# Context loaded by column quarters: keys turned on VectorE, float32 scores, context sums on four row strips

## The chip, the cores and the metric

The kernel runs on one core of a Trainium2 chip. Times are device microseconds of one execution. TensorE, VectorE, ScalarE, GpSimd and SyncE run their own instruction lists and meet at semaphores; ScalarE and SyncE start DMA transfers. In the profile they are PE (PEld for loads of stationary operands), DVE, ACT, POOL and SP (SPq for its DMA queue).

## The reference

A gated cross-attention block, then a gated feed-forward layer. x has 8 batches of 100 rows of 2048 values, the context 8 batches of 722 keys of 2048 values. The keys serve as values too. All is float32.

```
a = einsum('bqd,bkd->bqk', layernorm(x), ctx)        # 100 x 722 scores a batch, K = 2048
c = einsum('bqk,bkd->bqd', softmax(a), ctx)          # 100 x 2048, K = 722
x = x + tanh(g_xattn) * c
w = (unpack6(qweight) - zero_point) * scale          # 2048 x 2048 from packed 6-bit values
x = x + tanh(g_ffn) * (einsum('bsk,nk->bsn', layernorm(x), w) + bias)
```

## The kernel before

B = 8 batches, R = 100 rows, D = 2048 in CH = 16 chunks of 128, K = 722 keys. The context of a batch lies in `raw` as six tiles of up to 128 keys x 2048 columns, double-buffered over batches (`load_ctx`, L290; the first two batches in pieces of 512 and 1024 columns, L333).

Scores need the contraction (the 2048 columns) on the partitions, so keys and queries are turned by TensorE against an identity (`turn`, L1001). For each of 2 key groups x 16 chunks, three transposes put 361 keys into a PSUM bank; ScalarE copies them to `khi`, rounded to float32r (`keys_hi`, L547); VectorE subtracts that from the bank for the remainder `klo` (`keys_lo`, L903); then TensorE makes three float32r products: query high and low parts with `khi` (L1047), query high part with `klo` (L1049). Transposes run three fills ahead of products.

After the scores VectorE finds the row maximum (L754), ScalarE the exponential with its sum (L580). TensorE turns the probabilities E in two fills of three blocks (`probs`), ScalarE and VectorE split them into `ph` high and low.

Context sums (`attend`, L1085 and L1098): keys are on the partitions as loaded. Of the first five key tiles (three in the last batch), ScalarE makes a rounded copy `vhi` (L558) and GpSimd the remainder `vlo` (L492), in three slots; each such tile is 3 passes x 4 column quarters of 512, float32r products of 100 columns of weights. A tile not so split is multiplied in float32 (L1098, tile 5 with pT in all eight batches). Each quarter adds up in a bank of its own (`pv`; two of them are S0). VectorE then adds the result to x (`residual`, L775) and takes the second norm's statistics (L723).

The order of work is written out by hand. TensorE's list is scores(i+1), with the probabilities of batch i turned at its end, then attend(i), with the queries of batch i+2 turned near its end. VectorE's is residual(i-1), the keys of i+1 with statistics between, the probabilities' low halves, the maximum, second-norm statistics. SP issues, in order for each later batch b: x, the stored x1 of b-3, normalized rows of b-4, then each context tile of b once tile's readers in b-2 are done (`used`), with a load of x for the residual between.

The feed-forward part follows attend(7): unpacked weights and rows are turned on TensorE (L1124, L1001) and multiplied in f16 (L1157). The last 32 rows run as four products on four 32-column strips of the array at once (`multiply_tail`, L1170, with `tile_position`).

## Time and profile before

| | us |
|---|---|
| runs, median of 2 | 594.03 (587.98 and 600.08) |
| profiled execution | 582.5 |
| its span on the core | 580.7 |
| busy: PE / PEld | 569.3 / 410.8 |
| busy: DVE / ACT / POOL | 359.0 / 287.6 / 212.5 |
| DMA moved | 113.68 MB, mean 196 GB/s |

Busy time is summed over the span. Matmul records overlap their neighbours, so the time that one takes from TensorE is read as the pitch of a row of equal ones, not its duration.

### The profile page before, as it was taken

How to read it: one execution, taken by the hardware profiler on the slowest of the kernel's cores; microseconds unless marked ns; L12 is line 12 of the kernel's file. 1: busy time of each engine (PE TensorE's matmuls, PEld its weight loads, DVE VectorE, ACT ScalarE, POOL GpSimd, SP SyncE). 2: the span in 40 equal slices, each digit the busy share in tenths (PEclk: the TensorE clock that was granted, in tenths of full speed). 3: DMA queues.
4: the chain of work that ended last, by engine and by line, in shares of the span. 5: the costliest groups of instructions: out<-in, count | busy, mean ns of one | idle time of the engine just before them, and what ended most of it. 6: DMA issues, size and time to landing. Idle time of an engine off the chain costs nothing.

```text
span 580.7 us, 8745 instructions
## 1 busy us (share of the span) xinstructions
PE 569.3 (98%) x3454; PEld 410.8 (71%) x3454; DVE 359.0 (62%) x684; ACT 287.6 (50%) x451; POOL 212.5 (37%) x187
## 2 busy tenths in 40 slices
PE   6989999999999999999999999999999999999997
PEld 6979969968968968977987986655554444444445
DVE  5577717827836836745754773965949556636443
ACT  3667566568567666675775757445332211210000
POOL 3046187169159349339429619801000000000000
PEclk8999999999999999999999999999999999999999
DMA  7998759236838838737747575768626999995321
GB/s 240 274 320 231 208 172 319 67 106 223 258 111 255 246 81 271 265 94 256 253 126 273 192 266 191 257 262 313 200 88 194 201 157 222 166 133 156 87 55 41
DMA packets 40882, 113.68 MB, mean 196 GB/s; under 512 B 19640, under 2 KB 19896, under 8 KB 32226
## 3 DMA queue, kind: packets, MB, share of 16 engines
q1 hardware_dynamic: 24092, 108.12, 59.8%
q10 hardware_dynamic: 16750, 5.01, 8.7%
q8 instruction: 27, 0.44, 0.3%
q14 instruction: 13, 0.11, 0.1%
HBM read 89.26 MB, written 19.66 MB: 188 GB/s over the span
## 4 chain that ended last, share of the span: by engine, by line
PE 86%; DVE 6%; DMA 4%; ACT 1%; issue 1%; POOL 0%; SPq 0%
PE S L1157 18%; PE S L1047 13%; PE T L1001 9%; PE pv L1157 8%; PE pv L1085 8%; PE S L1085 8%; PE S L1049 7%; PE pv L1001 6%; DMA raw<-in_ctx 3%; PE pv L1098 3%; PE S L1098 3%; DVE xres L775 3%; PE T L1124 1%; DMA xa<-in_x 1%; DVE qT L893 1%
## 5 line engine op out<-in xcount | busy, mean ns | idle before, releaser
L492 POOL TENSOR_TENSOR vlo<-raw,vhi 128x2048 fp32r<-128x2048 f32 (+1 forms) x38 | 174.2, 4617 | 54.9 <-ACT vhi L558 54.9
L1047 PE MATMUL S<-khi,qT 128*100 128x362 f32 x512 | 141.8, 358 | 0.0
L1049 PE MATMUL S<-klo,qT 128*100 128x362 f32 x256 | 85.3, 333 | 0.3
L903 DVE TENSOR_TENSOR klo<-T,khi 128x361 fp32r<-128x361 f32 x128 | 66.1, 529 | 24.6 <-ACT khi L547 23.8
L903 DVE TENSOR_TENSOR klo<-pv,khi 128x361 fp32r<-128x361 f32 x128 | 65.3, 527 | 22.7 <-ACT khi L547 21.8
L547 ACT ACTIVATE khi<-T 128x361 fp32r<-128x361 f32 x128 | 58.6, 474 | 34.3 <-PE T L1001 34.1
L558 ACT ACTIVATE vhi<-raw 128x2048 fp32r<-128x2048 f32 (+1 forms) x38 | 71.9, 1908 | 6.9 <-PE S L1085 6.9
L547 ACT ACTIVATE khi<-pv 128x361 fp32r<-128x361 f32 x128 | 58.4, 476 | 28.7 <-PE pv L1001 28.5
L1157 PE MATMUL S<-raw 128*128 128x512 f16 x320 | 71.7, 379 | 0.0
L1047 PEld LDWEIGHTS S<-khi,qT 128*100 128x100 f32 x512 | 68.0, 168 | 0.0
L1001 PE MATMUL T<-ident,raw 128*128 128x128 f32 (+1 forms) x416 | 64.5, 270 | 1.4 <-DMA raw<-in_ctx 1.3
L1001 PE MATMUL pv<-ident,raw 128*128 128x128 f32 (+1 forms) x384 | 60.1, 268 | 0.3 <-DVE qT L893 0.3
L1001 PEld LDWEIGHTS T<-ident,raw 128*128 128x128 f32 (+1 forms) x416 | 53.6, 146 | 6.3 <-DMA raw<-in_ctx 1.7
L893 DVE TENSOR_TENSOR qT<-T,qT 128x400 fp32r<-128x400 f32 x28 | 14.8, 570 | 68.2 <-ACT qT L538 68.2
L1157 PEld LDWEIGHTS S<-raw 128*128 128x128 f16 x320 | 31.0, 98 | 36.4 <-issue 1.1
L1001 PEld LDWEIGHTS pv<-ident,raw 128*128 128x128 f32 (+1 forms) x384 | 49.4, 141 | 3.5 <-DVE qT L893 0.5
L1085 PE MATMUL pv<-vhi,ph 128*100 128x512 f32 (+1 forms) x152 | 49.8, 400 | 0.0
L1085 PE MATMUL S<-vhi,ph 128*100 128x512 f32 (+1 forms) x152 | 48.6, 392 | 0.0
L471 POOL TENSOR_SCALAR ln<-mr 100x1 f32<-100x1 f32 x16 | 4.1, 259 | 115.8 <-DVE mr L731 115.3
L627 ACT ACTIVATE xa<-raw 128x2048 f16<-128x2048 f16 x8 | 15.3, 1910 | 61.9 <-DVE raw L835 39.9
L1049 PEld LDWEIGHTS S<-klo,qT 128*100 128x100 f32 x256 | 42.2, 165 | 4.7 <-DVE klo L903 3.9
L1157 PE MATMUL pv<-raw 128*128 128x512 f16 x192 | 42.6, 379 | 0.0
(129 smaller groups left out, 744.5 us busy)
## 6 DMA issues: line engine op xcount, KB each, us to landing
raw<-in_ctx SPq DMA_DIRECT2D x24, 1024.0 KB, 9.0
raw<-in_L_ffn_qweight SPq DMA_DIRECT2D x16, 768.0 KB, 9.2
raw<-in_ctx SPq DMA_DIRECT2D x12, 840.0 KB, 8.8
rows_scratch<-xres SPq DMA_DIRECT2D x8, 800.4 KB
xres<-in_x SPq DMA_DIRECT2D x8, 800.0 KB
x_scratch<-xres SPq DMA_DIRECT2D x8, 800.0 KB
raw<-in_ctx SPq DMA_DIRECT2D x12, 512.0 KB, 12.3
late<-x_scratch SPq DMA_DIRECT2D x24, 256.0 KB, 8.4
```

Of the source, the lines that this page charges most:

```text
L492: pool.tensor_tensor(vlo[0:r, k, :], raw[0:r, b % 2, t, 0:D], vhi[0:r, k, :].bitcast(F32), ALU.subtract).then_inc(s_vlo, 1)
L547: act.activation(khi[:, (b * 2 * CH + f) % RING, 0:GW], T[k][:, 0:GW], ACT.Copy).then_inc(s_khi, 1)
L558: act.activation(vhi[0:ROWS[t], n % PAIRS, :], raw[0:ROWS[t], b % 2, t, 0:D], ACT.Copy).then_inc(s_vhi, 1)
L775: dve.scalar_tensor_tensor(out=piece, in0=pv[n][0:R, :], scalar=soft[0:R, i % 2, 3:4], in1=piece, op0=ALU.mult, op1=ALU.add).then_inc(s_x1, 1)
L893: dve.tensor_tensor(qT[:, 1, 4 * f:4 * f + 4, :], T[k][:, 0:4 * R].rearrange("p (c r) -> p c r", r=R), qT[:, 0, 4 * f:4 * f + 4, :].bitcas ...
L903: dve.tensor_tensor(klo[:, slot, 0:GW], T[k][:, 0:GW], khi[:, slot, 0:GW].bitcast(F32), ALU.subtract).then_inc(s_free[k], 1)
L1001: last = pe.transpose(dst(T[k]), src, ident[0:n, 0:n])
L1047: pe.matmul(into[0:R, g, 0:MW], qT[:, h, c, :], khi[:, slot, :], start=(c == 0 and h == 0), stop=False)
L1049: last = pe.matmul(into[0:R, g, 0:MW], qT[:, 0, c, :], klo[:, slot, :], start=False, stop=(c == CH - 1))
L1085: last = pe.matmul(pv[n][0:R, :], ph[0:r, p, t, :], v[0:r, k, n * 512:(n + 1) * 512], start=(first and a == 0), stop=(final and a == 2))
L1098: last = pe.matmul(pv[n][0:R, :], p, raw[0:r, b % 2, t, n * 512:(n + 1) * 512], start=first, stop=final)
L1157: last = pe.matmul(ACC[(j + k) % NA][0:r, cols], xT[m][:, h, c, :], WT[nb % 2][:, c, cols], start=(c == 0 and h == 0), stop=(c == CH - 1 a ...
```

## The change

Context tile t (128 keys) is no longer a block of 128 partitions x 2048 columns. Four transfers bring column quarter g (512 columns) of its keys to partitions 32g to 32g+31, as four blocks of 32 keys side by side. So a partition quarter holds every key's quarter of columns. VectorE transposes 32x32 blocks of this straight from SBUF to SBUF with a column step of 16, which leaves the contraction on all 128 partitions in the order 16p + c; one instruction turns 12 blocks of keys x 2 chunks (768 columns) into a ring of five slots, `rT`. Queries are turned with the same step and kept in float32 alone. A step of scores is two float32 products on that slot. There are no key transposes on TensorE, no `khi` and `klo`.

Context sums take blocks of 32 keys: 23 blocks x 3 passes x 4 quarters, where quarter g uses rows 32g to 32g+31 of the array and adds into bank g. All of the context is split into `vhi` and `vlo`, in units of two blocks with five slots. ScalarE makes every `vhi`; GpSimd makes nine of twelve `vlo` units, VectorE three (five in the last batch). The probabilities are turned once per block of 32 at four places, so that each partition quarter holds the block that it multiplies; five fills, spread over the scores of the next batch.

```diff
+    UNITS = -(-NBLK // 2)          # NBLK = 23 blocks of 32 keys, 12 units
+    SLOTS = 5
+    ON_VECTOR = [{7, 9, 11}] * LAST + [{1, 3, 5, 9, 11}]
+    PAIRS = [(12 * g, 12, c, 2) for g in range(2) for c in range(0, CH, 2)]
+    STEPS = [[(0, 4, c, min(6, CH - c)) for c in range(0, CH, 6)] + [(4, 8, c, min(3, CH - c)) for c in range(0, CH, 3)]
+             + PAIRS[CH // 2:]] + [PAIRS] * LAST
...
             def load_ctx(b, t):
-                sp.dma_start(raw[0:ROWS[t], b % 2, t, 0:D], ctx_in[b, FIRST[t]:FIRST[t] + ROWS[t], :]).then_inc(s_raw[b % 2][t], 16)
+                whole = 4 if t < NT - 1 else NBLK - 1 - 4 * (NT - 1)
+                first, last = P * t, P * t + 32 * whole
+                for g in (0, 2, 1, 3):
+                    sp.dma_start(tile_at(b, t)[32 * g:32 * g + 32, 0:whole * W].rearrange("i (k e) -> i k e", k=whole),
+                                 ctx_in[b, first:last, g * W:(g + 1) * W].rearrange("(k i) e -> i k e", i=32)).then_inc(s_raw[b % 2][t], 16)
...
             def used(b, t):
+                for u in (2 * t, 2 * t + 1):
+                    lo_made(sp, b, u)
+                sp.wait_ge(s_keys, BASE[b] + (FIRST_HALF[b] if t < HALF else len(STEPS[b])))
...
             for i in range(LAST):                                   # ScalarE
+                for f in range(PF):
+                    probs(i, f)
+                    if i >= 2 and f == 2:
+                        ln2_norm(i - 2)
                 exps(i + 1)
+                context_hi(i, 5)
                 if i + 2 < B:
                     ln1_norm(i + 2)
+                    contexts_hi(i, range(6, 10))
+                    queries(i + 2, (0, 1))
+                    contexts_hi(i, range(10, UNITS))
+                    queries(i + 2, (2, 3))
+                    contexts_hi(i + 1, range(SLOTS))
...
+            def context_lo(b, u):                                   # VectorE
+                k, n, keys = unit_at(b, u)
+                dve.wait_ge(s_vhi, b * UNITS + u + 1)
+                dve.tensor_tensor(vlo[:, k, 0:n], keys, vhi[:, k, 0:n].bitcast(F32), ALU.subtract).then_inc(s_vlo[1], 1)
...
+            def keys_turned(b, steps, between={}):
+                for s in steps:
+                    first, blocks, c, n = STEPS[b][s]
+                    step = BASE[b] + s
+                    if c == 0:
+                        for t in range(first // 4, (first + blocks) // 4):
+                            landed(dve, b, t)
+                    if step >= RING:
+                        dve.wait_ge(s_scored, step - RING + 1)
+                    at = first % (4 * HALF) * W
+                    keys = raw[:, b % 2, first // (4 * HALF), at:at + blocks * W].rearrange("p (k j c) -> p c k j", j=32, c=CH)
+                    dve.transpose(rT[:, step % RING, 0:n * blocks * 32], keys[:, c:c + n]).then_inc(s_keys, 1)
+                    if s in between:
+                        between[s]()
...
             for i in range(LAST):
                 if i >= 1:
                     residual(i - 1)
+                hooks = {6 + 2 * f: lambda f=f: probs_lo(i, f) for f in range(PF)}
                 if i + 2 < B:
+                    hooks |= pieces_of(i + 2, 9, 2)
...
+                keys_turned(i + 1, range(RING, len(PAIRS)), hooks)
                 row_max(i + 1)
                 if i >= 1:
                     ln2_stats(i - 1)
                 coef(i + 1)
                 if i + 2 < B:
+                    for u in sorted(ON_VECTOR[i]):
+                        context_lo(i, u)
+                    keys_turned(i + 2, range(RING))
...
             def queries(b, fills=range(4)):                         # TensorE
+                    pe.wait_ge(s_q, b + NCH)
+                    turn("q", b, f, [(at(j, R), xa[0:R, 4 * f + j:D:CH], R) for j in range(4)])
             def scores(b, between={}):
...
+                for s, (first, blocks, c, n) in enumerate(STEPS[b]):
+                    if s in between:
+                        between[s]()
+                    step = BASE[b] + s
+                    pe.wait_ge(s_keys, step + 1)
...
+                    for e in range(n):
+                        last = pe.matmul(into[0:R, g, begin:begin + width], qT[:, c + e, :],
+                                         rT[:, step % RING, e * blocks * 32:e * blocks * 32 + width],
+                                         start=(c + e == 0), stop=(c + e == CH - 1))
+                    last.then_inc(s_scored, 1)
...
             def attend(b, between={}):
+                for block in range(NBLK):
...
+                    if h == 0:
+                        lo_made(pe, b, u)
+                    k = (b * UNITS + u) % SLOTS
+                    for a, (p, v) in enumerate(((0, vhi), (0, vlo), (1, vhi))):
+                        for g in range(Q):
+                            if block == 0 and a == 0 and b >= 1:
+                                pe.wait_ge(s_x1, (b - 1) * NCH + g + 1)
+                            last = pe.matmul(pv[g][0:R, :], ph[32 * g:32 * g + r, p, (block - g) % NBLK, :],
+                                             v[32 * g:32 * g + r, k, h * W:(h + 1) * W],
+                                             start=(block == 0 and a == 0), stop=(final and a == 2), tile_position=(32 * g, 0))
...
             for i in range(LAST):
-                scores(i + 1, {2 * CH: lambda: probs(i)})
+                scores(i + 1, {5 + 2 * f: lambda f=f: probs(i, f) for f in range(PF)})
                 if i + 2 < B:
-                    attend(i, {4: lambda: queries(i + 2, (0, 1)), 5: lambda: queries(i + 2, (2, 3))})
+                    attend(i, {11: lambda: queries(i + 2, (0, 1)), 15: lambda: queries(i + 2, (2, 3))})
```

In the last two context sums, the rest of VectorE's list (weight unpacking, the feed-forward rows' low halves, the residual in two halves) is interleaved with the low halves of context by hand.

## Rows read from the trace of the kernel before

**Rows 1.** Windows by stage: length, busy us (instructions), clock, DMA share, GB/s.
```profile
12.30:36.00 23.70, 22.37 (x158) 21.19 (x157) 16.14 (x32) 15.94 (x29) 0.00 (x0) 0.94 1.02 294
...
217.40:263.00 45.60, 45.53 (x285) 37.96 (x284) 27.62 (x56) 30.71 (x50) 26.89 (x22) 1.00 0.64 203
...
350.70:386.50 35.80, 35.80 (x196) 22.76 (x195) 24.15 (x35) 22.46 (x26) 25.10 (x16) 1.00 0.69 246
386.50:442.00 55.50, 54.05 (x354) 31.66 (x353) 39.77 (x72) 18.53 (x28) 3.29 (x12) 1.00 0.55 179
```

**Rows 2.** The page's chain that ended last, by engine.
```profile
PE 86%; DVE 6%; DMA 4%; ACT 1%; issue 1%; POOL 0%; SPq 0%
```

**Rows 3.** Windows of one steady batch: scores, then context sums.
```profile
222.80:249.20 26.40, 26.33 (x191) 24.46 (x190) 20.44 (x41) 18.88 (x36) 16.15 (x14) 1.00 0.78 245
249.20:268.30 19.10, 19.10 (x94) 13.46 (x93) 7.12 (x16) 11.77 (x16) 10.64 (x8) 1.00 0.45 148
```

**Rows 4.** Chain in order of time: start, us, engine, tile, line, count.
```profile
76.10 0.46 PE S L1085 x2
...
77.49 1.72 PE pv L1098 x4
...
86.26 2.72 DVE xres L775 x4
...
171.83 0.69 PE T L1001 x8
...
340.45 0.53 PE T L1001 x6
...
358.53 0.96 PE T L1001 x8
...
362.27 0.91 PE T L1124 x16
...
431.95 2.03 PE T L1001 x16
...
480.23 1.84 PE S L1170 x32
```

**Rows 5.** Groups by shape on TensorE: busy us, mean ns of one, idle before.
```profile
L1085 PEld LDWEIGHTS S<-vhi,ph 128*100 128x100 f32 x120 | 19.7, 164 | 7.9
...
L1098 PE MATMUL pv<-raw,pT 105*100 105x512 f32 x32 | 15.0, 591 | 0.0
...
L1180 PEld LDWEIGHTS S<-parts_hi,fold_r 128*32 128x32 f32 x2 | 0.2, 110 | 0.2
```

**Rows 6.** Groups by shape on VectorE.
```profile
L832 DVE TENSOR_SCALAR raw<-raw 128x512 uint16<-128x512 uint16 x48 | 26.1, 593 | 0.0
...
L881 DVE TENSOR_TENSOR late<-late 128x512 f32<-128x512 f32 x23 | 15.9, 692 | 0.8
...
L893 DVE TENSOR_TENSOR qT<-T,qT 128x400 fp32r<-128x400 f32 x28 | 14.8, 570 | 68.2 <-ACT qT L538 68.2
...
L754 DVE TENSOR_REDUCE soft<-S 100x1 f32<-100x722 f32 x6 | 5.5, 910 | 2.6 <-PE S L1049 2.6
...
L747 DVE TENSOR_SCALAR xa<-xa,mr 100x2048 f32<-100x2048 f32 x1 | 1.3, 1276 | 0.0
```

**Rows 7.** Groups by shape: context split on GpSimd and ScalarE.
```profile
L492 POOL TENSOR_TENSOR vlo<-raw,vhi 128x2048 fp32r<-128x2048 f32 x30 | 137.5, 4610 | 50.5 <-ACT vhi L558 50.5
...
L558 ACT ACTIVATE vhi<-raw 128x2048 fp32r<-128x2048 f32 x30 | 56.7, 1908 | 6.5 <-PE S L1085 6.5
```

**Rows 8.** Window in the start: length, busy us, clock, DMA share, GB/s.
```profile
16.00:20.00 4.00, 4.00 (x32) 3.81 (x31) 2.63 (x6) 2.31 (x6) 0.00 (x0) 1.00 1.04 325
```

**Rows 9.** DMA issues by line: count, KB each, median us to landing.
```profile
raw<-in_ctx SPq DMA_DIRECT2D x24, 1024.0 KB, 9.0
...
xa<-rows_scratch SPq DMA_DIRECT2D x1, 256.1 KB, 7.3
```

**Rows 10.** SP's issues in order of time: start, us, line, count.
```profile
2.30 6.40 SPq L333 DMA_DIRECT2D raw<-in_ctx  x12
```

More of the change, by code:

```diff
@@ L347, in _ @@
                     rows_out(b - 4)
-                for t in range(3):
+                for t in range(HALF):
                     used(b - 2, t)
@@ L352, in _ @@
                     next_xres(b - 2)
-                for t in (3, 5, 4):
+                for t in range(HALF, NT):
                     used(b - 2, t)
@@ L502, in _ @@
             rstd(0, 1)
-            pool.wait_ge(s_q, NCH + 1)
-            for t in range(PAIRS):
-                context_lo(0, t)
+            contexts_lo(0, range(SLOTS))
             for i in range(B):
@@ L510, in _ @@
                     rstd(1, i - 1)
-                for t in range(PAIRS, halved(i)):
-                    context_lo(i, t)
+                contexts_lo(i, range(SLOTS, UNITS))
                 if i >= 1 and i != LAST - 1:
@@ L517, in _ @@
                 if i < LAST:
-                    for t in range(PAIRS):
-                        context_lo(i + 1, t)
+                    contexts_lo(i + 1, range(SLOTS))
             for m in (1, 2):
@@ L767, in coef, with residual @@
                 dve.tensor_scalar(soft[0:R, b % 2, 3:4], soft[0:R, b % 2, 2:3], tg[0:R, 0:1], None, ALU.mult).then_inc(s_coef, 1)
-            def residual(i):
+            def residual(i, pieces=range(NCH)):
                 dve.wait_ge(s_xres[i % 2], 16 * (i // 2) + 16)
                 dve.wait_ge(s_coef, i + 1)
-                for n in range(NCH):
+                for n in pieces:
                     dve.wait_ge(s_pv, i * NCH + n + 1)
@@ L1050, in scores @@
-                last.then_inc(s_scores, 1)
-            def probs(b):
+                if b >= 2:
+                    pe.wait_ge(s_exp, b)
+                for d in range(2, 4):
+                    written("q", b, d)
+                for s, (first, blocks, c, n) in enumerate(STEPS[b]):
[3 more added lines that the diff above has]
+                    pe.wait_ge(s_keys, step + 1)
+                    g = first // (4 * HALF)
+                    begin = 512 - GK + 32 * first if g == 0 else 32 * (first - 4 * HALF)
+                    width = min(32 * blocks, K - 32 * first)
+                    for e in range(n):
[3 more added lines that the diff above has]
+                    last.then_inc(s_scored, 1)
```

477 lines of the change are left out of this document (208 added, 269 removed).

## The prediction

> **What bounds the kernel now.** The windows by stage come first [rows 1]. TensorE is busy for all but 0.07 us of a steady batch (45.53 of 45.60 us), while VectorE, ScalarE and GpSimd are busy 27.6, 30.7 and 26.9 us and the DMA engines 0.64 of the time. The attention part is the first 386.5 us, the feed-forward part the other 194. Only the start is a DMA stage: from 12.3 to 36 us the engines are full at 294 GB/s. The page's chain of waits says the same: 86% of the span is TensorE, 4% DMA [rows 2]. So a steady batch costs what TensorE's instructions cost one behind the other, and one batch splits at 249.2 us into 26.4 us of scores with the probabilities' transposes and 19.1 us of context sums with the queries' transposes [rows 3].
>
> **Prices on TensorE**, from the chain of waits, where a piece's length over its count is the pitch [rows 4]. A float32r product of 512 columns costs 0.46 / 2 = 0.23 us. A float32 product is two records: in the code the tile with pT has 32 products, and the groups by shape hold 32 records on each of two pairs of banks [rows 5]; four records take 1.72 us, so a product of 512 columns costs 0.86 us, 1.68 ns a column. A transpose of the probabilities costs 0.53 / 6 = 0.088 us, one of the queries 0.69 / 8 = 0.086 us, one of 128 rows 0.96 / 8 = 0.12; those whose source steps over elements cost 2.03 / 16 = 0.127 us. Four f16 products on four column strips of the array run at 1.84 / 32 = 0.058 us each.
>
> **Scores.** Removed: 96 float32 transposes and 96 float32r products a batch, 26.4 - 0.5 = 25.9 us. Added: 32 float32 products, 16 of 384 and 16 of 338 columns, 11,552 columns in all: 19.4 us, about 10 times 1.9. The probabilities now take 23 transposes, not 6: 2.0 us. Together 21.4 us in place of 26.4.
>
> **Context sums.** Removed: 60 float32r products (13.8 us) and 4 float32 products (3.4 us). Added: 23 blocks x 3 passes x 4 quarters = 276 float32r products, each with its own load of 100 weights. No row shows row tiles. The lower end is four at once, as on the column strips: 69 groups x 0.23 = 15.9 us; the upper end is one by one, 276 x 0.23 = 63.5 us. A middle end comes from the weight loads: a load of 100 columns lasts 164 ns and one of 32 columns 110 [rows 5], so 0.79 ns a column, and four loads that could not overlap need 0.32 us a group, 22 us in all. I take 15.9 us: the nearest row is the column strips, each row strip reads partitions of its own and each quarter adds into a bank of its own, and before, a load of 164 ns hides behind products at 0.15 to 0.23 us. The queries now read every 16th element; at the stepping price 16 transposes cost 2.0 us, not 1.4. Together 17.9 in place of 19.1.
>
> The Trainium skill ("TensorE: Matmul & The Clock Gate", Part 3, measured speedup) gives 3.07 times for four row tiles of 512 columns, not 4; by it the sums would take about 20.7 us and the whole some 38 us more, an estimate; no run here shows it, and it would be a form of the first rival below.
>
> So TensorE alone needs 39.3 us a batch, 6.2 less than the 45.5 of [rows 3], if nothing makes it wait.
>
> **VectorE** gets the new main work. A turned step is 768 elements a partition. Two durations, 570 ns for 400 elements and 910 for 722 [rows 6], give 1.06 ns an element, so 0.96 us for 768 and, since consecutive instructions overlap a little, a pitch of 0.87. Neither the operation nor its step of 64 bytes is in the trace. The lower bound is the one-source operation on SBUF, 1,276 ns for 2,048 elements, which gives about 0.5 us; the upper one is GpSimd's 2.25 ns an element, 1.73 us. I take 0.87, as the row that steps by 12 bytes costs 593 ns for 512 elements, no more than its neighbours. A batch then holds 16 x 0.87 = 13.9 for the keys, 2.7 residual [rows 4], 5.5 for two sets of row statistics (eight times 512 elements at 692 ns), 3.3 for the probabilities' low halves (2,300 elements at 570 per 400), 0.9 maximum, some 0.4 for small ones, and 3.1 for three low halves of context (1,024, 1,024 and 512 elements, 692 for 512 and 1.06 an element beyond): 29.8 us. It fits under 39.3, but not evenly. During scores VectorE must first do the residual and then eleven of the sixteen steps with the probabilities and statistics between; the first part of the probabilities is turned on TensorE only at step 5 (about 6.5 us in), and VectorE waits for it with all later keys queued behind. Following the two lists step by step, keys of steps 12 to 15 come 0.1 to 0.5 us late each: about 0.9 us a batch.
>
> **ScalarE** drops its 32 key copies and has 12 context copies of about 1.0 us for 5 of 1.9 [rows 7]: below today's 30.7, so covered. **GpSimd** goes from five operations of 4.61 us to nine of 2.3: 20.9 and the 3.8 that it has beside them today (26.9 - 5 x 4.61), 24.7 us, covered too. The unit with least slack is the first after the maximum: maximum 0.9, exponential in two pieces 1.2, copy 1.0, low half 2.3 and the handovers put it about 5.9 us after the scores, and its block comes at 6.9. Low halves on VectorE and GpSimd at once read SBUF together, which no row shows; the lower end is nothing, the upper that they take turns, three operations of up to 2.3 us a batch. Part of this is covered by the five keys turned ahead; I put 0.8 us on the path.
>
> **DMA.** A batch moves 5.9 MB of context and four times 0.82 MB: 9.2 MB in 41.5 us is 222 GB/s, below the 294 to 325 of the saturated start, whose pieces were also 2 and 4 KB runs [rows 8]. Context is now 28 transfers on 32 partitions rather than 6 on 128. SP's issue costs up to 6.40 / 12 = 0.53 us each, 15 us a batch on SP's queue [rows 10], which has the room but lets a tile's last transfer start some 1.6 us after its first. The last tile is freed some 17 us after the scores end and, at the 9 us of a landing [rows 9], arrives about 26 us after; its keys are wanted at 27. One microsecond of slack is little, so 0.5 us goes on the path. Taken together: waits of 2.2 us, a batch of **41.5 us**, 4.0 less.
>
> **Start and end.** The start stays bound by two batches of context. The second half of each can be turned only when its three tiles are there (about 30 and 50 us at 300 GB/s) and then takes 8 steps, 9.1 us: the first context sums end near 80 us where they end near 84 now (the first residual follows at 86.3 [rows 4]); I take 4 us less, with bounds of 8 less (no gaps) and 17 more (context at 200 GB/s). At the end, the last two context sums and their extras cost 45.5 us from 341 to 386.5 [rows 1, 4]; now 2 x 15.9, 2.0 of probabilities, 1.9 of rows (16 at 0.12) and 3.6 of weights (four of 0.91) make 39.3. The last sums' third and fourth quarter wait for the residual, which VectorE now does behind other work, 2.5 us, and about 1 us for low halves: 43, 2.5 less.
>
> **Sum.** Five batches x 4.0 = 20, one more scores 3.6, end 2.5, start 4: 30 us less. The profiled execution took 582.5 us, its span 580.7: own time after, 552. The median of the runs shown is 594.03, 2% above it; the same 30 us off that is 564. I state the middle, **558 us**.
>
> **Rivals.**
> *Row tiles overlap only in part.* Weight loads go one behind the other, wholly or by half. For it: 276 loads of 100 columns in 16 us, far denser than any stretch shown, while the strips' loads have 32 columns. Against it: loads hide now. At 0.28 to 0.32 us a group, 69 x 0.05 to 0.09 x 8 adds 28 to 50 us: 586 to 608 on the stated base, no change or slower. Chance 0.13. No overlap at all adds 380 us, near 940: 0.03; this is also the case that the change doesn't do what it says.
> *VectorE becomes the bound, slower than before.* The step of 64 bytes makes a turned step 1.73 us: VectorE needs 43.6 us a batch, some 49 with its waits for the probabilities, and seven batches of 7.5 us more give 610. It decides from about 1.15 us a step, where a batch is back at 45.5. For it: nothing here reads SBUF with so long a step; against it, the 12-byte row. Chance 0.13.
> The Trainium skill ("SBUF — State Buffer", the DMA port swizzle, its note on cachelines) says that accesses which go to a new 16-byte line each time pay a penalty; by it this rival would hold. The 593 ns of the 12-byte row, which changes line on three reads of four, do not agree with it.
> *Context on 32 partitions loads slower.* A transfer of 256 KB on 32 partitions took 7.3 us to land, one of 1,024 KB on 128 took 9.0 [rows 9], but both stood in a queue. Below 9.2 MB / 45.5 us = 202 GB/s all the gain of a batch is gone and the start is up to 17 us later: 585 to 610. Chance 0.10.
> *TensorE never waits.* 6.2 x 5, 5.0, 6 and 6 us less: own time 534, 540 on the stated base. Chance 0.08.
>
> **How the numbers follow.** Forecast 0.53, own range 543 to 580. Faster by over 2% (about what can be told from no change here) means below 582: forecast 0.53, TensorE never waiting 0.08, and mild forms of the rivals 0.05, 0.66 in all. Within 2%: half of partial overlap and most of the DMA case, 0.14. Slower: 0.20. The range 532 to 612 leaves out no overlap, the tails of VectorE's case, and a little below.
>
> **What would show it.** Right: score records at 0.3 us pitch on keys, groups of four context products every 0.23 us, turned keys under 1 us, batches of 40 to 43 us with TensorE above 95% busy. Wrong: context sums over 20 us a batch, VectorE busy through a batch with TensorE waiting for keys, first steps of a second half waiting for DMA, or low halves on VectorE lengthened beside GpSimd's.

## The result: slower, 650 us against a forecast of 558

The changed kernel takes 650.28 us (median of 11 runs, 647.35 to 660.12), the kernel before beside it 589.29 (10 runs): 1.109 times as long, 95% interval 1.104 to 1.114. That lies outside the range (532 to 612), and the sign is wrong. The profiled execution took 656.42 us with a span of 654.6, so it stands a little above its median, as that of before stands a little below; the spans differ by 73.9 us.

First what came as forecast. TensorE's timeline in a steady batch; each line is two products on one pair of banks, the columns as in [rows 4]:

```profile
144.26 0.40 PE L1116 MATMUL pv<-vhi,ph 32*100 32x512 f32 x2
144.27 0.39 PE L1116 MATMUL S<-vhi,ph 32*100 32x512 f32 x2
144.48 0.40 PE L1116 MATMUL pv<-vhi,ph 32*100 32x512 f32 x2
...
144.71 0.40 PE L1116 MATMUL pv<-vlo,ph 32*100 32x512 f32 x2
```

Four products on four row quarters start every 0.22 to 0.23 us, as put down. With the queries' transposes the context sums of this batch take 18.7 us (134.8 to 153.5), where the forecast had 17.9.

Then the windows that answer to [rows 1, 8]: one steady batch from maximum to maximum, two stretches of the start, and the end (last maximum to last residual).

```profile
134.90:181.50 46.60, 42.71 (x383) 27.50 (x387) 42.68 (x43) 21.45 (x28) 27.52 (x26) 1.00 0.65 167
16.00:20.00 4.00, 4.00 (x22) 4.00 (x22) 0.00 (x0) 2.00 (x2) 0.00 (x0) 0.53 1.11 247
35.00:40.00 5.00, 0.00 (x0) 0.00 (x0) 0.16 (x1) 0.00 (x0) 0.00 (x0) 0.50 1.08 235
...
384.00:450.70 66.70, 51.23 (x671) 36.22 (x671) 49.03 (x61) 38.28 (x48) 35.19 (x30) 0.89 0.51 179
```

VectorE, the third engine in the line, is now busy as long as TensorE (42.7 of 46.6 us; 27.6 before). In the start the DMA engines are as full as before but move 235 to 247 GB/s, not 294 to 325. From 35 to 40 us hardly any engine computes, and TensorE's granted clock falls to 0.50, the lower of its levels (1.2 GHz). The page's chain of waits [rows 2] lies on TensorE for 32% only, and the list of waits (us in total, times, longest) has TensorE waiting for turned keys:

```profile
PE 32%; DVE 31%; DMA 18%; SPq 7%; ACT 6%; issue 5%; POOL 0%; DVEq 0%; ACTq 0%
...
PE S L1090 <- DVE rT L941: 52.6, 49, 10.2
```

The groups by shape on VectorE and GpSimd, as in [rows 6, 7] (mean ns of one behind the busy time, then the idle time before and its releaser):

```profile
L941 DVE STREAM_TRANSPOSE rT<-raw 128x768 f32<-128x768 f32 x127 | 183.7, 1472 | 31.8 <-DMA raw<-in_ctx 30.1 <-PE S L1090 1.7
L838 DVE TENSOR_TENSOR vlo<-raw,vhi 128x1024 fp32r<-128x1024 f32 x18 | 51.6, 2890 | 28.4 <-ACT vhi L592 28.4
L838 DVE TENSOR_TENSOR vlo<-raw,vhi 128x512 fp32r<-128x512 f32 x8 | 20.5, 2566 | 0.7 <-ACT vhi L592 0.7
...
L534 POOL TENSOR_TENSOR vlo<-raw,vhi 128x1024 fp32r<-128x1024 f32 x70 | 177.7, 2569 | 33.2 <-ACT vhi L592 33.2
```

Transfers and SP's issues, answering to [rows 9, 10]: count, KB each and median us to landing; then start, us and count of one run of issues.

```profile
raw<-in_ctx SPq DMA_DIRECT2D x160, 256.0 KB, 7.8
...
27.16 22.17 SPq L335 DMA_DIRECT2D raw<-in_ctx  x24
```

The second batch's issues take 0.92 us each, where 0.53 was the price. The DMA engines are full meanwhile (a share of 1.08 from 35 to 40 us); whether that is what holds SP up was not tested.

In the groups above a turned step takes 1.47 us (pitch 1.42: five in 7.11), not 0.87; a low half on VectorE 2.9 us, not 1.22; and VectorE waits 30 us for context. The last is the chain in the last scores (start, us, what), where the code has the unpacking of the first weight tile between two keys, and two lines of VectorE's timeline there (the wait before each in brackets):

```profile
354.38 16.48 DMA raw<-in_L_ffn_qweight
...
371.81 1.37 DVE rT L941
```

```profile
363.96 1.47 DVE L941 STREAM_TRANSPOSE rT<-raw 128x768 f32<-128x768 f32 x1 [5.19 <-DMA raw<-in_ctx]
...
370.89 0.51 DVE L869 TENSOR_SCALAR raw<-raw 128x512 uint16<-128x512 uint16 x1 [3.52 <-DMA raw<-in_L_ffn_qweight]
```

In these scores VectorE stood 5.2 us for context and then 3.5 us for the weights, with the remaining keys behind them in its list.

Where the 73.9 us of span lie, and what the experiments below make of each stage (profiled executions, us, that of e14 9 us above its median; a stage ends with a row maximum, the end with the last residual):

| stage | before | after | e1 | e5 | e6 | e7 | e14 |
|---|---|---|---|---|---|---|---|
| start, to the second maximum | 69.2 | 88.0 | 85.4 | 82.4 | 89.5 | 85.4 | 78.1 |
| a batch, mean of the next five | 45.5 | 48.1 | 43.3 | 46.6 | 46.3 | 45.7 | 43.7 |
| the last scores | 45.6 | 55.5 | 53.7 | 51.2 | 54.2 | 53.9 | 47.7 |
| end, two context sums | 44.8 | 66.6 | 66.9 | 65.7 | 54.3 | 54.7 | 56.3 |
| feed-forward rest | 193.4 | 203.9 | 210.3 | 207.3 | 198.4 | 197.5 | 208.6 |
| VectorE waits for context | none | 30.1 | 45.9 | 12.2 | 31.1 | 44.2 | 17.5 |

After less before: start 18.8, five batches 12.9, last scores 9.9, end 21.8, rest 10.5.

The rest can be followed in the chain in order of time, one line of before and then two of after:

```profile
386.49 2.17 PE S L1157 x10
```

```profile
450.92 4.43 PE S L1176 x10
...
560.89 16.42 PE pv L1176 x64
```

The first ten products take 4.43 us, not 2.17: the granted clock is 0.50 from 451 to 455.4 us, after TensorE had stood for 3.3 us, and 1.00 in before. The 64 products take 16.42 us, where 64 of these took 13.81 before; ahead of them TensorE had waited 4.2 us for a DMA transfer that turns weights (`raw<-xa`), and the clock is 0.51 in the first 5 us behind it. This wait is 9.6 us in e1 and 7.0 in e14, and is missing in before, e6 and e7. What makes these transfers late was not tested.

### The profile page after: what moved, and what is told of

Read it like the earlier page. It is cut to its first block, busy times and chain, and to the rows that moved or that the text cites. A ratio compares the mean times of both kernels' runs of the same rounds, so it can differ in the third digit from the quotient of the medians.

```text
span 654.6 us, 10397 instructions
## 1 busy us (share of the span) xinstructions
PE 569.8 (87%) x4270; PEld 341.5 (52%) x4270; DVE 481.0 (73%) x576; ACT 216.3 (33%) x278; POOL 220.7 (34%) x219
## 4 chain that ended last, share of the span: by engine, by line
PE 32%; DVE 31%; DMA 18%; SPq 7%; ACT 6%; issue 5%; POOL 0%; DVEq 0%; ACTq 0%
PE S L1176 15%; DVE rT L941 14%; DMA xa<-in_x 9%; DVE vlo L838 8%; PE pv L1176 8%; SPq L335 5%; DMA raw<-in_ctx 3%; DMA raw<-xa 3%; DMA raw<-in_L_ffn_qweight 3%; PE pv L1116 2%; ACT vhi L592 2%; PE T L1059 2%; DVE ph L829 2%; DVE stats L762 2%; PE S L1090 1%
## 5 line engine op out<-in xcount | busy, mean ns | idle before, releaser
L1090 PE MATMUL S<-rT,qT 128*100 128x338 f32 (+3 forms) x544 | 187.5, 488 | 55.6 <-DVE rT L941 52.6
L941 DVE STREAM_TRANSPOSE rT<-raw 128x768 f32<-128x768 f32 x129 | 185.1, 1462 | 31.8 <-DMA raw<-in_ctx 30.1
L534 POOL TENSOR_TENSOR vlo<-raw,vhi 128x1024 fp32r<-128x1024 f32 x70 | 177.7, 2569 | 33.2 <-ACT vhi L592 33.2
L1090 PEld LDWEIGHTS S<-rT,qT 128*100 128x100 f32 x544 | 88.7, 180 | 137.4 <-DVE rT L941 87.1
L1116 PE MATMUL S<-vhi,ph 32*100 32x512 f32 (+1 forms) x736 | 129.0, 403 | 0.0
L1116 PE MATMUL pv<-vhi,ph 32*100 32x512 f32 (+1 forms) x736 | 126.2, 403 | 2.4 <-POOL vlo L534 2.4
L592 ACT ACTIVATE vhi<-raw 128x1024 fp32r<-128x1024 f32 x96 | 94.9, 1021 | 18.9 <-PE S L1116 15.3
L838 DVE TENSOR_TENSOR vlo<-raw,vhi 128x1024 fp32r<-128x1024 f32 (+1 forms) x26 | 71.6, 2790 | 29.1 <-ACT vhi L592 29.1
L1116 PE MATMUL S<-vlo,ph 32*100 32x512 f32 (+1 forms) x368 | 77.4, 397 | 0.0
L1116 PE MATMUL pv<-vlo,ph 32*100 32x512 f32 (+1 forms) x368 | 75.2, 397 | 0.0
```

Of the source, the lines that this page charges most:

```text
L534: pool.tensor_tensor(vlo[:, k, 0:n], keys, vhi[:, k, 0:n].bitcast(F32), ALU.subtract).then_inc(s_vlo[0], 1)
L592: act.activation(vhi[:, k, 0:n], keys, ACT.Copy).then_inc(s_vhi, 1)
L838: dve.tensor_tensor(vlo[:, k, 0:n], keys, vhi[:, k, 0:n].bitcast(F32), ALU.subtract).then_inc(s_vlo[1], 1)
L941: dve.transpose(rT[:, step % RING, 0:n * blocks * 32], keys[:, c:c + n]).then_inc(s_keys, 1)
L1090: last = pe.matmul(into[0:R, g, begin:begin + width], qT[:, c + e, :], rT[:, step % RING, e * blocks * 32:e * blocks * 32 + width], start= ...
L1116: last = pe.matmul(pv[g][0:R, :], ph[32 * g:32 * g + r, p, (block - g) % NBLK, :], v[32 * g:32 * g + r, k, h * W:(h + 1) * W], start=(bloc ...
```

## Experiments

All times are medians, each beside runs of the kernel before on the same chip (583.6 to 590.4 us). Of the times that a theory expected, those of e5, e6 and e14 alone were met.

**e1, keys at a step of 4 bytes.** The scores pair wrong columns, so the time alone counts.

```diff
-    keys = raw[...].rearrange("p (k j c) -> p c k j", j=32, c=CH)
+    keys = raw[...].rearrange("p (k c j) -> p c k j", j=32, c=CH)
```

> The changed kernel, but each turned step reads its 32 columns side by side, not every 16th (the queries stay as they are, so scores are of other column pairs; the work is the same). Theory A, the 64-byte step makes a turned step 1.4 us: the step falls to about 0.87 us and a steady batch from 46.5-49 to 41-43 us, the whole by 30 to 40 us to some 610-620. Theory B, the turning itself costs 1.4 us in any order: steps stay at 1.4 us and the whole within 1%.

630.41 us (626.0 to 634.82), ratio 1.078 (1.043 to 1.114). Its group by shape on VectorE:

```profile
L941 DVE STREAM_TRANSPOSE rT<-raw 128x768 f32<-128x768 f32 x127 | 117.8, 952 | 46.0 <-DMA raw<-in_ctx 45.9
```

The step costs 0.52 us on every turned block, 66 us of VectorE in all, yet the kernel gains some 20, not the 30 to 40 expected. The first two steady batches take 41.2 and 40.9 us; the later ones take 44.2 to 45.4, and VectorE now waits 46 us for context, not 30. The next wait was right behind.

**e12, the step by batch.** Only durations count here.

```diff
+    apart = (16, 1, 2, 4, 8, 16, 1, 2)[b]          # step in 4-byte elements
-    keys = raw[...].rearrange("p (k j c) -> p c k j", j=32, c=CH)
+    keys = raw[...].rearrange("p (k j c) -> p c k j", j=32, c=apart)
...
```

> The changed kernel with the step between the elements that a turned key block reads changed by batch: 4 bytes in the keys of batches 1 and 6, 8 in 2 and 7, 16 in 3, 32 in 4, 64 in 0 and 5 (the scores pair wrong columns, so only durations count). If a new 16-byte line at each element is what costs, the duration rises from 0.95 us at 4 bytes through 8 to about 1.47 at 16 and stays there at 32 and 64. If it is another limit (larger steps, say 32 or 64 bytes), 16 bytes still takes near 0.95. Time of the whole some 630 to 645 us.

The timeline of VectorE, one line each of batches 2 to 6, that is of 8, 16, 32, 64 and 4 bytes:

```profile
121.69 0.96 DVE L946 STREAM_TRANSPOSE rT<-raw 128x768 f32<-128x768 f32 x1
...
165.90 1.58 DVE L946 STREAM_TRANSPOSE rT<-raw 128x768 f32<-128x768 f32 x1
...
212.95 1.57 DVE L946 STREAM_TRANSPOSE rT<-raw 128x768 f32<-128x768 f32 x1
...
261.88 1.48 DVE L946 STREAM_TRANSPOSE rT<-raw 128x768 f32<-128x768 f32 x1
...
312.37 0.96 DVE L946 STREAM_TRANSPOSE rT<-raw 128x768 f32<-128x768 f32 x1
```

A step of 8 bytes is free, one of 16 costs all there is to cost. The whole took 652.74 us in its one run, not the 630 to 645 expected. The Trainium skill ("SBUF — State Buffer", the DMA port swizzle, its note on cachelines: two accesses to a 16-byte line are needed for the full rate) agrees with these five durations; 1.58 in place of 0.96 us is what the line costs here. The same note gives four float32 values as the stride that is free; here a step of four values, 16 bytes, costs 1.58 us.

**e2 and e3, all low halves on GpSimd**, without and with the keys of e1.

```diff
-    ON_VECTOR = [{7, 9, 11}] * LAST + [{1, 3, 5, 9, 11}]
+    ON_VECTOR = [set()] * B
```

> The changed kernel with every low half of context on GpSimd, none on VectorE. Theory A, VectorE's three low halves (2.9 us each instead of 1.2) wait for GpSimd's operation on the SBUF ports, and VectorE is the bound: GpSimd's operations fall from 2.57 to about 2.3 us, VectorE loses 8.7 us a batch, but GpSimd's seven in a row (16 us after the scores) delay the context sums by some 3 us, so a batch gets 0 to 4 us shorter; the end stage, with five low halves on VectorE, gets 8 to 15 us shorter; the whole 620 to 645. Rival, no sharing of ports (2.9 us is what VectorE needs): GpSimd's operations stay at 2.57 us, GpSimd becomes the bound of the sums, and the whole is no shorter than now.

> Both edits of the two kernels before. Theory A: steps 0.87 us, no low half on VectorE; VectorE is off the path, a batch is TensorE's 39 to 43 us or GpSimd's, the whole 590 to 610. Theory B (turning costs 1.4 us anyhow): as the second kernel.

664.09 and 639.72 us: no gain. The groups of e3 on VectorE and GpSimd:

```profile
L943 DVE STREAM_TRANSPOSE rT<-raw 128x768 f32<-128x768 f32 x127 | 117.9, 954 | 103.2 <-DMA raw<-in_ctx 103.2
...
L534 POOL TENSOR_TENSOR vlo<-raw,vhi 128x1024 fp32r<-128x1024 f32 x88 | 206.8, 2384 | 21.1 <-ACT vhi L592 21.1
```

Alone, GpSimd's low half takes 2.38 us, not 2.57. But it makes them one behind the other, a tile comes free for the next load only when both of its units are made, and VectorE waits 103 us for context.

**e6, low halves divided by time.** GpSimd makes units 0 to 4 ahead of a batch's sums, VectorE units 5 to 11 during them.

```diff
-    ON_VECTOR = [{7, 9, 11}] * LAST + [{1, 3, 5, 9, 11}]
+    ON_VECTOR = [set(range(5, 12))] * B            # and the end's list in ScalarE's order
```

> The changed kernel with the low halves divided by time rather than alternately: GpSimd makes units 0 to 4 of each batch, before its sums, VectorE all of units 5 to 11, during them; the end's list is put in the order that ScalarE copies them. Theory (a low half takes VectorE 1.23 us, and 2.9 only because it waits until GpSimd has finished all that it has in hand): 128x1024 on VectorE falls to 1.2 to 1.5 us, seven of them cost no more than three before (8.6 us), tiles come free earlier, and the end from the last maximum to the last residual falls from 66 us to about 55; 620 to 640 us. Rival (two inputs and one output of SBUF simply cost VectorE 2.5 to 2.9 us): VectorE's batch grows from 42.6 to about 53 us and the whole to about 700.

634.73 us (629.85 and 639.60), as expected by the theory.

```profile
L838 DVE TENSOR_TENSOR vlo<-raw,vhi 128x1024 fp32r<-128x1024 f32 x48 | 56.6, 1218 | 10.2 <-ACT vhi L592 9.5
...
L534 POOL TENSOR_TENSOR vlo<-raw,vhi 128x1024 fp32r<-128x1024 f32 x40 | 93.9, 2382 | 35.5 <-ACT vhi L592 35.5
```

1.218 us: the price of the prediction, as long as GpSimd is idle. In the changed kernel the end shows what happens otherwise, in two lines of VectorE's timeline and one of GpSimd's:

```profile
389.50 1.25 DVE L838 TENSOR_TENSOR vlo<-raw,vhi 128x1024 fp32r<-128x1024 f32 x1 [1.61 <-ACT vhi L592]
392.27 9.25 DVE L838 TENSOR_TENSOR vlo<-raw,vhi 128x1024 fp32r<-128x1024 f32 x1 [1.52 <-ACT vhi L592]
...
391.09 9.36 POOL L534 TENSOR_TENSOR vlo<-raw,vhi 128x1024 fp32r<-128x1024 f32 x4
```

VectorE's one operation lasts until GpSimd's four are through. So the time in the trace is waiting, not work, and e6 takes 12 us off the end and 1.8 off a batch. The Trainium skill ("GPSIMD Engine Reference", its table of specifications) says that GpSimd's way to SBUF is shared with VectorE, in contention with instructions of two SBUF inputs; these lines agree.

**e4, e5, e9: the transfers.** e4 and e5 bring a column quarter of 128 keys to 128 partitions (scores of wrong pairs, time alone), e5 the last tile as 64 and 18 rows in place of 82. e9 keeps what is computed: one transfer has all four quarters of 32 keys.

```diff
+    for g in range(Q):                                                                          # e4
+        sp.dma_start(tile_at(b, t)[0:rows, g * W:(g + 1) * W], ctx_in[b, P * t:P * t + rows, g * W:(g + 1) * W]) ...
...
+    for first, rows in ((0, P),) if t < NT - 1 else ((0, 64), (64, REST)):                      # e5
...
+    sp.dma_start(tile_at(b, t)[:, k * W:(k + 1) * W], ctx_in[b, at, :].rearrange("i (g e) -> g i e", g=Q)) ...   # e9
```

> The changed kernel, but every context transfer is 128 keys on 128 partitions x 512 columns (2 KB runs, four a tile as now; values end up in other places than the scores expect, the work on them is the same). Theory D, transfers to 32 partitions run slower: the start moves at 290 to 320 GB/s in place of 235, the second maximum comes 12 to 18 us earlier than 88 us, and the batches that wait for x (48.9, 49.4, 48.7 us) fall to 46.5; the whole 625 to 640. Rival, the 2 KB runs are what is slow, or the start is VectorE's: the rate stays near 235 to 250 GB/s and the whole within 1%.

> As e4 (each transfer brings one column quarter of 128 keys to 128 partitions, scores of wrongly paired keys, so its time alone counts), but the last tile comes as 64 and 18 rows a quarter, as in the change, not as 82. Theory (a transfer that writes 32 partitions moves 235 GB/s, one that writes 128 moves 300 or more, and the loss of e4 came from the transfers of 82 rows alone, which kept the engines at 0.14 to 0.20): full engines at 300 to 380 GB/s through the start, first maximum of the second batch near 76 us, not 88, VectorE's wait for context under 15 us, not 30; the steady batch stays near VectorE's 42.6 us plus waits, 45 to 46.5; 620 to 640 us. Rival (the rate is set by the memory or by SP's issues, not by the partitions): 640 to 660 us, as the changed kernel, with the engines full at 235 GB/s.

> The changed kernel with one edit: a transfer no longer brings one column quarter of four blocks of keys to 32 partitions, but all four quarters of one block of 32 keys to 128 partitions. Runs are 2 KB and a transfer is 256 KB as before; what is computed stays the same. Theory (32 partitions are what limits a transfer to 235 GB/s): the start at 260 GB/s or above, first maximum near 56 us, not 61.5, VectorE's wait for context near 12 us, not 30, batches of 46.5 us throughout, as with VectorE alone the bound; 630 to 645 us. Rival (a descriptor list that goes back to partitions of another quarter is no faster): as the changed kernel, 645 to 660.

e4 took 686.04 us (ratio 1.174, 1.133 to 1.214), e5 638.26 (1.092, 1.079 to 1.104), e9 886.92. Windows of the start, the last two columns DMA share and GB/s; two of e4, three of e5, one of e9:

```profile
28.00:32.00 4.00, 0.00 (x0) 0.00 (x0) 0.00 (x0) 0.00 (x0) 0.00 (x0) 0.64 0.13 50
44.00:48.00 4.00, 4.00 (x11) 1.89 (x10) 4.00 (x5) 0.00 (x0) 0.00 (x0) 0.72 1.06 390
```

```profile
8.00:12.00 4.00, 0.00 (x0) 0.00 (x0) 2.47 (x6) 0.00 (x0) 1.21 (x3) 0.97 1.05 402
28.00:32.00 4.00, 0.00 (x0) 0.00 (x0) 0.00 (x0) 0.00 (x0) 0.00 (x0) 1.00 1.07 197
36.00:40.00 4.00, 3.69 (x7) 2.00 (x8) 4.00 (x5) 0.00 (x0) 0.00 (x0) 0.50 1.06 388
```

```profile
15.00:25.00 10.00, 5.58 (x30) 5.61 (x31) 3.79 (x3) 2.00 (x2) 0.00 (x0) 0.54 0.26 102
```

The engines are full in the second to the fifth line. At best they move 388 to 402 GB/s on 128 partitions, where the change moves 235 to 247 on 32, with the same runs of 2 KB. They do not keep this up: from 28 to 32 us e5 moves 197 GB/s with full engines, after SP had issued the last tile's 64 and 18 rows; which transfers fell into that window was not taken apart. The kernel before moved 294 to 325 to 128 partitions [rows 1, 8], so the partitions are not all that counts. In e5 the wait for context falls to 12 us and the steady batches take 46.5 to 47.0: VectorE's list, with its waits for other engines, sets them. (Its second maximum, at 82.4 us, misses the expected 76.) The shares of 0.13 and 0.26 are another matter: they are two and four of 16 engines, in e4 while the tile of 82 rows came, in e9 with four quarters as the slowest dimension of every transfer. By the Trainium skill ("DMA: Bandwidth & Descriptors", the section on why a DMA increments its semaphore by 16) a transfer uses the largest number of engines up to 16 that divides the slowest dimension of both sides: 2 for 82, 4 for 4. The shares agree.

e10 and e11 put e9's transfers under e7's other edits (e11 with the unpacking moved too) and so say nothing on their theory: 861.37 and 859.03 us, with VectorE 303 us behind context in e10.

> All three supposed losses taken away at once, and the whole computed: transfers on 128 partitions (e9), keys read at a step of 4 bytes with the queries in that order, and low halves divided by time (e7). Theory (turned step, taking turns with GpSimd, and transfers on 32 partitions are all that separates the middle from TensorE's own time): first maximum near 55 us, VectorE's wait for context under 15 us in all, batches of 41 to 43 us, last scores and the end as in e7 (54 and 55 us); 590 to 605 us. Rival (tiles are freed too late for the next load whatever its rate): batches of 44 to 48 us with VectorE waiting for context as in e7, 610 to 622.

> e10 with the unpacking of the first weight tile behind the last scores, not between their keys. Theory (the keys queue behind the wait for weights, some 4 to 5 us): last scores shorter by 5 to 6 us, the end longer by less than 3, 586 to 602 us, 2 to 4 below e10. Rival (the 3 us of unpacking then stand on the end's path, and the weights behind them are late in the feed-forward part, as e8's 203 us against e7's 198 suggest): no gain on e10, or 2 to 4 us more.

**e7 and e8, on from e6.** e7 is e6 with the keys of e1 and the queries in that order, turned by four small products with the identity; e8 adds ScalarE's queue for quarters 2 and 3 of the first batch, and moves the unpacking behind the last scores.

```diff
+    for g in range(Q):
+        last = pe.matmul(dst(T[k])[32 * g:32 * g + 32, :], src[g], ident[0:n, 0:n],
+                         start=True, stop=True, tile_position=(0, 32 * g))
```

> e6 with keys read at a step of 4 bytes, as in e1, and the queries put in the same order, so that the whole is computed: each quarter of 32 query columns is turned by a float32 product with the identity on its own column strip, 64 a batch in place of 16 transposes. Theory (VectorE's step and the turns with GpSimd are the two losses of the middle): turned step 0.95 us, VectorE under 36 us a batch, batches 42 to 45 us, set by TensorE and by the landing of context; 595 to 615 us. Rival (landing of context at 235 GB/s sets the batch, whoever frees the tiles): batches stay at 45 us or above as in e1, 615 to 630.

> e7 with two more edits. ScalarE's queue brings quarters 2 and 3 of the first batch, so that two transfers on different partitions are under way at once; and the unpacking of the first weight tile stands behind the last scores, not between their keys. Theory (32 partitions limit a transfer; keys queue behind the wait for weights): above 260 GB/s in the first 20 us and a first maximum earlier by 3 to 5 us than e7's; last scores shorter by 4 to 8 us; 580 to 605 us. Rival (two rings share the same rate, and the weights are then late at the end): start as e7, end as e7, 595 to 620.

621.88 us (ratio 1.065, 1.055 to 1.076) and 622.84 (1.064, 1.056 to 1.072). e7 misses its 615 by 7 us and lands where its rival put it, with VectorE waiting for context:

```profile
L941 DVE STREAM_TRANSPOSE rT<-raw 128x768 f32<-128x768 f32 x127 | 117.7, 954 | 44.2 <-DMA raw<-in_ctx 44.2
```

The same 3 us of the start, e7's and then e8's:

```profile
14.00:17.00 3.00, 2.33 (x48) 2.14 (x41) 0.38 (x1) 2.39 (x4) 0.00 (x0) 0.91 1.09 244
```

```profile
14.00:17.00 3.00, 0.23 (x8) 0.23 (x12) 2.65 (x7) 0.00 (x0) 1.59 (x4) 0.50 1.06 349
```

Two transfers on different quarters at once move 349 GB/s here, one after another 244; from 8 to 20 us the means are 291 and 244, all with full engines. But the first rows of x landed 12.1 us after their issue, not 5.7, so the first maximum came later (61.1 against 57.3), not earlier. The last scores took 47.5 us, not 53.9, while the end and the rest took 8 us longer: the unpacking had only changed its place. The whole missed the 580 to 605 expected, and its rival's 620.

**e13 and e15, both queues in all batches**, on e7 and on the changed kernel.

```diff
+    for t in range(HALF):                 # ScalarE, behind contexts_hi(i, range(6, 10)) and queries(i + 2, (0, 1))
+        used(i, t)
+        load_ctx(i + 2, t)                # quarters 2 and 3; SP's list keeps 0 and 1
...
```

> e7 (keys at a step of 4 bytes, low halves divided by time, everything computed) with context brought by two queues in all batches: SP's quarters 0 and 1, ScalarE's quarters 2 and 3; only the first three tiles of the first batch come by SP alone, so that the first rows of x are not held up as in e8. Theory (what made e7 wait 44 us for context is the rate of one transfer after another on 32 partitions; two on different quarters together moved 279 to 349 GB/s in e8): engines full near 300 GB/s up to 45 us, second maximum near 78 us, not 85, VectorE's wait for context under 20 us, batches of 41 to 44 us; 590 to 610 us. Rival (context is late because tiles come free late, and ScalarE, which now waits for that and issues 14 transfers a batch, delays its own copies): batches of 44 to 48 us as in e7, 612 to 630.

> The changed kernel with the two queues of e13 as its one edit. Theory: the start is 5 to 7 us shorter, VectorE's wait for context falls from 30 us to under 15, batches of 46.5 us as in e5 because VectorE alone sets them; 630 to 642 us. Rival (two queues share one rate; ScalarE's waits delay the sums): no gain, 645 to 665.

696.32 us (ratio 1.190, 1.176 to 1.205) and 737.05 (1.259, 1.235 to 1.284): both expectations missed. The issues of one batch in e13, SP's and ScalarE's:

```profile
129.79 35.82 SPq L335 DMA_DIRECT2D raw<-in_ctx  x12
...
158.06 3.68 ACTq L574 DMA_DIRECT2D raw<-in_ctx  x6
```

ScalarE comes to its issues 28 us after SP's first ones, and VectorE then waits 130 us for context. So this tests the place in ScalarE's list, not the rate; it shows how little slack a load has.

**e14, three causes taken away**: e5's transfers with e7's other edits (scores of wrong pairs, time alone).

> What e10 was meant to show, with transfers that use all 16 engines: one column quarter of 128 keys to 128 partitions, as in e5 (scores of wrongly paired keys, so its time alone counts), keys at a step of 4 bytes and low halves divided by time, as in e7. Theory (turned step, turns with GpSimd and transfers on 32 partitions are what separates the middle from TensorE's own time): first maximum near 53 us, VectorE's wait for context under 20 us, batches of 41 to 43 us, end of 55; 590 to 605 us. Rival (tiles come free too late, whatever the rate): batches of 44 to 48 us, 610 to 622.

601.93 us (598.32 to 611.01), within what was expected; ratio 1.027 (1.013 to 1.040). VectorE's group, and the first steady batch:

```profile
L936 DVE STREAM_TRANSPOSE rT<-raw 128x768 f32<-128x768 f32 x127 | 117.9, 954 | 21.8 <-DMA raw<-in_ctx 17.5 <-PE S L1096 4.3
...
119.80:162.20 42.40, 42.13 (x495) 27.91 (x499) 33.58 (x47) 21.70 (x28) 20.31 (x22) 1.00 0.57 159
```

The change against e7 is in the context's transfers alone; it is worth 20 us, and the wait falls from 44 to 18. TensorE is busy for 42.13 of 42.40 us again, VectorE for 33.6. The first two batches, 41.8 and 42.3 us, are close to the forecast's 41.5, though not by its sum: that had 39.3 us of work for TensorE and 2.2 of waits. The later ones take 44.5 to 45.2.

**e16, e17, e18: the later batches.** From batch 4 on, counted from 0, SP's list has the store of normalized rows ahead of the context tiles. The three runs move it behind the first three tiles, in e7, in the changed kernel and in e14.

```diff
-                if b >= 4:
-                    rows_out(b - 4)
                 for t in range(HALF):
                     used(b - 2, t)
                     load_ctx(b, t)
                 if b >= 4:
+                    rows_out(b - 4)
                     next_xres(b - 2)
```

> e7 (everything computed) with one more edit in SP's list: the store of the normalized rows of batch b-4 stands behind the first three tiles of batch b's context, not ahead of them. Theory (from the fourth batch on SP stands 12 to 17 us before that store, which waits for ScalarE, while the first tiles are already free; so the loads start some 10 us late and the batches grow from 42 to 44 up to 50 us): VectorE's wait for context falls from 44 to under 30 us, the later batches to 43 to 45 us, 600 to 615 us. Rival (the loads wait for the low halves in any case, and the rate on 32 partitions sets the rest): no gain, 617 to 627.

> The changed kernel with that edit alone. Theory: its later batches, 48.7 to 49.5 us, come down to the 46.6 of the first two, which VectorE sets; five batches and the last, 12 to 16 us in all: 635 to 645. Rival (the first loads are not what is late): 647 to 655.

> e14 (transfers on 128 partitions, keys at a step of 4 bytes, low halves divided by time; scores of wrongly paired keys, so its time alone counts) with the same edit. Theory: the batches of 44.5 to 45.2 us come down to the 42 of the first two, about 2.5 us each for four, VectorE's wait for context from 17.5 to under 10 us: 588 to 597 us. Rival: 600 to 605, as e14.

647.01, 676.66 and 623.59 us, each 22 to 26 longer than its base: missed, all three. SP's waits (what it waited for: us in total, times, longest), in e14 and then in e18, name what was added:

```profile
SPq L351 <- DMA rows_scratch<-xres: 14.9, 2, 9.1
```

```profile
SPq L351 <- DMA rows_scratch<-xres: 46.6, 6, 9.0
```

The load of x behind the store uses the store's buffer. Next to each other, SP stands up to 9 us for the store's landing with three context tiles queued behind. So my edit made a wait, and what costs the later batches some 2 to 3 us each stays open.

## Why the prediction was wrong, point by point

The sum gave 30.1 us less and the span grew by 73.9, so it is off by 104: the five batches by 32.9, the end 24.3, the start 22.8, the last scores 13.5 and the feed-forward rest 10.5.

**The failed step is the turned step at 0.87 us**, the largest single part: put right alone (e1), the first two steady batches take the forecast's 41, and the whole 20 us less. The rest of the loss lies in the terms further down. Its bounds, 0.5 and 1.73, held the measured 1.42; I chose by the row that steps by 12 bytes (593 ns), "no more than its neighbours". That reading was wrong. The next row in the code, of the same shape and type, reads without a step (and has one logical operation, not two) and costs half:

```profile
L835 DVE TENSOR_SCALAR raw<-raw 128x512 uint16<-128x512 uint16 x16 | 4.6, 286 | 0.0
```

So the trace of before had a hint that a stepping read costs more, and the sentence that holds the 12-byte row against the rival does not stand. e12 shows that a step of 16 bytes or more has a price of its own in this operation. The rival "VectorE becomes the bound" gave the mechanism and the point from which it decides, 1.15 us; it had 0.13, and the page that spoke for it was set aside for a row of another operation and element size. The 1.15 us does not come out of the rival's own figures: 49 us at 1.73 falls back to 45.5 at about 1.5. By those the step alone would not have made a batch longer than before, and the low halves were needed too; no run has the slow step with low halves at 1.22 us in their old places.

**The low halves on VectorE** were right at 1.22 us for an idle GpSimd (e6: 1.218) and wrong where it runs. "Taking turns" was the upper bound; I put 0.8 us on the path for it. Measured: 8.75 us for three in a batch, not 3.1.

With these two prices put into the list of the prediction, VectorE's batch is 29.8 + 16 x (1.42 - 0.87) + (8.75 - 3.1) = 44.3 us; measured are 42.7 busy in 46.6. The entries of the list were complete, its prices were not.

**DMA.** I took the start at 300 GB/s, since the saturated start of before had runs of the same size; the number of partitions was the difference that I named and then priced by two landings in a queue. To the second maximum the start came 18.8 us later; by the prediction's mark, the end of the first context sums, 19 (106.6 us against 87.4 in before), not 4 earlier, and just past the bound of 17. The rate is a part of that only: with the transfers of e5 the second maximum comes 5.6 us earlier, with all three causes gone 9.9. Of the 8.9 left, e14's trace shows one long wait of VectorE, for the second half of the first batch's context:

```profile
36.72 0.98 DVE L936 STREAM_TRANSPOSE rT<-raw 128x768 f32<-128x768 f32 x1 [11.22 <-DMA raw<-in_ctx]
```

In the batches the rate cost 1.5 us each (e5) and more where VectorE got faster (e1, e7); of the 17.5 us of waits for context left in e14, 14.3 lie in the start.

**The three rivals were not exclusive.** Each had 0.10 to 0.13 and a time of its own, 585 to 610. Two of them held, and a third loss, put at 0.8 us in the forecast, came with them; 612 as the upper end supposed one at a time.

**The last scores** (55.5 us, where the forecast shortened them by 3.6) had the wait for context (5.2 us) and a wait that I did not look for: an unpacking whose weights land 16.5 us after their issue, with keys behind it in VectorE's list (3.5 us). e14, with no wait for context in them and 3.1 us for the weights, still takes 47.7.

**The end** was put at 43 and took 66.6. e6 shows 12 of it as turns with GpSimd, for which the forecast had about 1 us. In e14 56 are left, with TensorE busy for 49; the forecast had 39 of work for it, and what the other 10 are was not taken apart.

**The feed-forward rest** stood in the sum at nothing, without a reason. It grew by 10.5 us, of which 4.2 are one wait for turned weights and some 4.9 are products at the lower clock, 2.3 in the first ten and 2.6 in the 64 behind the wait. In the other runs it grew by 4 to 17.

**Right**: row tiles at full rate (0.23 us a group; the Trainium skill, "TensorE: Matmul & The Clock Gate", Part 3, measured speedup, has 3.07 times for four, and the measurement is 4 times), the prices of the sums and of the scores on TensorE (in e14 eight score records of 384 columns run from 146.84 to 149.42 us, 0.32 each), ScalarE covered, and, partly by luck, the first batches near 41.5 us once the three causes are gone. But even then the whole is not faster than before: 602 against 590. In e14's profile the five batches gain 9.1 us, while the start loses 8.9, the last scores 2.1, the end 11.5 and the rest 15.2. No version measured beats the kernel before.

## What to carry to other kernels

When work moves from one engine to another, the new engine's price decides, and it is not read from a row of another operation: where the bounds lie on both sides of the point that decides, as here, the rival deserves more than 0.13. Look which element step the new reading has, which other engine uses SBUF with two inputs at that moment, and how many partitions a transfer writes; a saving on one then shows up as the wait on the next. Rivals with separate mechanisms can all come true at once: add their times before setting the upper end.

## What the runs showed of the hardware that was not expected

- A 32x32-block transpose of 768 float32 elements on VectorE: 0.96 us at steps of 4 and 8 bytes, 1.57 at 16 and 32, 1.47 at 64.
- VectorE's operation on two SBUF inputs, 1.22 us alone, lasted until GpSimd was through with all that it had in hand: 8.75 us for three beside three, 9.25 for one beside four.
- Transfers to 32 partitions moved 235 to 247 GB/s with full engines, two queues on different quarters up to 349 (291 on the mean of 8 to 20 us), transfers to 128 partitions 388 to 402 at best; 82 rows or a slowest dimension of four left most engines idle (shares of 0.13 and 0.26).
- Four row tiles of 32 rows, each with its own load of 100 weights, start every 0.22 to 0.23 us: four times the rate of full products at 0.23 us each.
